# Layer 0's K-tiles moved to the ends of layer 1's tiles, and the embeddings' sort spread out

**Trace summary.** How to read it: one execution, slowest core, us unless ns; L and a number is a source line. 1 busy time by engine, 2 the same in 40 slices (tenths; PEclk the granted TensorE clock), 3 DMA queues, 4 the chain that set the end, 5 groups by cost and what they waited for, 6 DMA issues and landing times.

```text
span 951.8 us, 14370 instructions
## 1 busy us (share of the span) xinstructions
PE 867.6 (91%) x3572; PEld 660.0 (69%) x3572; DVE 760.1 (80%) x2380; ACT 763.3 (80%) x2559; POOL 680.0 (71%) x650
## 2 busy tenths in 40 slices
PE   0326999999999999999999999989999999999997
PEld 0114777777777777767777777767777777777763
DVE  0123798896889999887888999978898899998882
ACT  1316998987888989888888898888888889989852
POOL 6772888786878888885788788865666666676560
PEclk9999999999999999999999999999999999999999
DMA  9045666666666666666666666666566666665430
GB/s 263 12 125 154 153 149 152 144 151 162 149 156 158 149 144 140 155 143 149 158 147 162 160 147 148 140 153 143 145 158 152 147 159 149 140 143 109 84 73 0
DMA packets 57718, 133.84 MB, mean 141 GB/s; under 512 B 8785, under 2 KB 22321, under 8 KB 57538
## 3 DMA queue, kind: packets, MB, share of 16 engines
q0 software_dynamic: 22528, 69.22, 38.8%
q1 hardware_dynamic: 32178, 59.94, 19.6%
q10 hardware_dynamic: 2928, 3.76, 1.3%
HBM read 62.64 MB, written 5.24 MB: 71 GB/s over the span
## 4 chain that ended last, share of the span: by engine, by line
PE 82%; issue 9%; POOL 3%; ACT 2%; DVE 2%; another core or an unknown queue 1%; DMA 1%; POOLq 0%; DVEq 0%; ACTq 0%
PE ya L651 15%; PE ya L652 13%; PE ya L653 13%; PE yd L651 10%; PE yd L652 10%; PE yd L653 10%; PE acc L652 3%; PE acc L651 3%; PE acc L653 3%; ACT scaled L439 1%; POOL quarter L305 1%; PE acc L674 1%; PE ya L750 1%; DVE acc L568 1%
## 5 line engine op out<-in xcount | busy, mean ns | idle before, releaser
L439 ACT ACTIVATE scaled<-ya,emb 128x128 f32<-128x128 f32 x2304 | 645.9, 386 | 91.8 <-PE ya L653 84.1
L568 DVE SCALAR_TENSOR_TENSOR acc<-yd,emb,acc 128x128 f32<-128x128 f32 x1408 | 394.7, 343 | 51.6 <-PE yd L653 51.4
L651 PE MATMUL ya<-w_hi,prev_hi 128*128 128x512 f32 x576 | 243.2, 422 | 11.0 <-DVE prev_lo L534 5.4
L305 POOL TENSOR_TENSOR quarter<-scaled 128x512 f32<-128x512 f32 x128 | 197.9, 1546 | 71.0 <-DMA scaled<-scaled 51.4
L652 PE MATMUL ya<-w_lo,prev_hi 128*128 128x512 f32 x576 | 227.4, 395 | 0.0
L653 PE MATMUL ya<-w_hi,prev_lo 128*128 128x512 f32 x576 | 226.8, 394 | 0.0
L298 POOL DMA_DIRECT2D scaled<-scaled x128 | 117.6, 919 | 119.3 <-ACT scaled L439 112.6
L651 PE MATMUL yd<-w_hi,prev_hi 128*128 128x512 f32 x448 | 176.7, 394 | 1.8 <-DVE pooled_b L587 1.5
L652 PE MATMUL yd<-w_lo,prev_hi 128*128 128x512 f32 x448 | 175.7, 392 | 0.0
L653 PE MATMUL yd<-w_hi,prev_lo 128*128 128x512 f32 x448 | 175.7, 392 | 0.0
L651 PEld LDWEIGHTS ya<-w_hi,prev_hi 128*128 128x128 f32 x576 | 108.6, 189 | 83.0 <-ACT scaled L439 37.8
(11 more groups left out here) (68 smaller groups left out, 719.9 us busy)
## 6 DMA issues: line engine op xcount, KB each, us to landing
scaled<-scaled POOLq DMA_DIRECT2D x128, 512.0 KB, 8.1
xb<-xt_scratch SPq DMA_DIRECT2D x64, 512.0 KB
x<-xt_scratch SPq DMA_DIRECT2D x64, 192.0 KB
xm<-xt_scratch SPq DMA_DIRECT2D x32, 256.0 KB
emb<-in_tbl,idx POOLq DMA_INDIRECT x128, 4.0
scaled<-in_L_rec_filter SPq DMA_DIRECT2D x8, 256.0 KB
xt_scratch<-xt_stage SPq DMA_DIRECT2D x7, 256.0 KB
xt_scratch<-xt_stage SPq DMA_DIRECT2D x9, 128.0 KB
```

What stands on the lines that cost most here:

```text
L305: pool.tensor_tensor(four, piece[:, 0:C], piece[:, C:2 * C], ALU.add).then_inc(quartered, 1)
L439: op = act.activation(scaled[:, tile % PR, C * j + N * i:C * j + N * (i + 1)], ya[:, n % RA, N * i:N * (i + 1)], ACT.Copy, scale=scale_of( ...
L568: dve.scalar_tensor_tensor(after, y_part, scale_of(tile, HB * j + i), before, ALU.mult, ALU.add).then_inc(chained, 1)
L651: pe.matmul(dst, v_hi, m_hi, start=start, stop=False)
```

**Starting point.**

- time, median of 3: 954.28 us (953.75 to 955.1)
- profiled execution, its span: 953.77 us, 951.8 us
- busy share PE, DVE, ACT, POOL: 91%, 80%, 80%, 71%
- chain that ended last: PE 82%, issue 9%, POOL 3%, ACT 2%, DVE 2%
- mean of one: ACT scaling 128x128, ACT high half: 386 ns, 614 ns
- mean of one: DVE add of 128x128, low half, product: 343 ns, 681 ns, 694 ns

**Computes.**

```python
e = stack([tbl_f[ids[:, f]] for f in range(32)], axis=1)      # (512, 32, 32): B, F, D
x0 = prev = e
for W in (filter_0, filter_1):                                # (1, 32*32, 128), (1, 32*128, 128)
    z = einsum('bhd,bmd->bhmd', x0, prev).reshape(b, h*m, d)
    prev = relu(einsum('bpd,pn->bnd', z, W[0])); outs.append(prev)
z = concatenate(outs, axis=1).sum(-1)                         # (512, 256)
h = maximum(concatenate([z, dense_ctx], 1) @ W_top1 + b_top1, 0)
h = maximum(h @ W_top2 + b_top2, 0)
y = h @ W_top3
```

**Modification.** Each of the next chunk's K-tiles now stands behind the last bank of a tile: behind tile 0 K-tile 1, behind tile 1 K-tile 2, behind tile 2 K-tile 3 and the rest, behind tile 3 K-tile 0 of the chunk after. ScalarE's and VectorE's steps for them move accordingly. The sort of the embeddings is cut in four, one piece behind each scaled bank of tile 0, and the two groups of transposes stand at (1, 2) and (2, 2) in place of both ahead of tile 1.

```diff
+        TURNS = ((1, 2), (2, 2))
+        SORT_PARTS = 4
 # ScalarE
-                    if turning and q == 1:
-                        bt = (c + TURN_LEAD) // CPB
-                        act.wait_ge(gathered[bt], 16 * F)
-                        sort_d(bt, slice(0, F))
-                        stage_xt(bt, 0)
-                        stage_xt(bt, 1)
                     for j in range(AQ[q]):
+                        if turning(c) and (q, j) in TURNS:
+                            stage_xt((c + TURN_LEAD) // CPB, TURNS.index((q, j)))
                         scale_bank(c, q, j)
-                        if c + 1 < CHUNKS:
-                            if (q, j) == (0, 2):
-                                split_high(c + 1, 1)
-                            if (q, j) == (1, 1):
-                                split_high(c + 1, 2)
-                            if (q, j) == (1, 3):
-                                split_high(c + 1, 3)
-                            if (q, j) == (2, 3):
-                                prev_high(c + 1)
+                        if turning(c) and q == 0 and j < SORT_PARTS:
+                            bt = (c + TURN_LEAD) // CPB
+                            if j == 0:
+                                act.wait_ge(gathered[bt], 16 * F)
+                            sort_d(bt, slice(F * j // SORT_PARTS, F * (j + 1) // SORT_PARTS))
...
+                        elif j == 0 and (q < 3 and c + 1 < CHUNKS):
+                            split_high(c + 1, q + 1)
+                        if j == 0 and (q == 3 and c + 2 < CHUNKS):
+                            split_high(c + 2, 0)
+                        if (q, j) == (3, 1) and c + 1 < CHUNKS:
+                            prev_high(c + 1)
                         if c + 2 < CHUNKS:
-                            if (q, j) == (2, 0):
+                            if (q, j) == (2, 2):
                                 copy_xm(c + 2)
-                            if (q, j) == (3, 2):
+                            if (q, j) == (3, 3):
                                 small_high(c + 2)
-                            if (q, j) == (3, 4):
-                                split_high(c + 2, 0)
 # VectorE
-                            if (q, j) == (0, 0):
-                                split_low(c + 1, 0)
-                                product(c + 1, 1)
...
-                            if (q, j) == (3, 0):
-                                prev_low(c + 1)
-                            if (q, j) == (3, 1):
-                                add_to_sum0(c + 1)
-                        if c + 2 < CHUNKS and (q, j) == (3, 2):
-                            product(c + 2, 0)
+                        if j == 0 and (q < 3 and c + 1 < CHUNKS):
+                            split_low(c + 1, q + 1)
+                        if j == 0 and (q == 3 and c + 2 < CHUNKS):
+                            split_low(c + 2, 0)
+                        if j == 2 and (q < 2 and c + 1 < CHUNKS):
+                            product(c + 1, q + 2)
+                        if j == 2 and (q >= 2 and c + 2 < CHUNKS):
+                            product(c + 2, q - 2)
+                        if (q, j) == (3, 1) and c + 1 < CHUNKS:
+                            prev_low(c + 1)
+                            add_to_sum0(c + 1)
 # TensorE
                         if tile >= 0 and j < DQ[tile % DC]:
                             bank_d(tile, j)
-                        if c + 1 < CHUNKS:
-                            if (q, j) == (0, 2):
-                                layer0(c + 1, 0)
-                            if (q, j) == (1, 1):
-                                layer0(c + 1, 1)
-                            if (q, j) == (1, 3):
-                                layer0(c + 1, 2)
-                            if (q, j) == (2, 1):
-                                layer0(c + 1, 3)
-                                layer0_rest(c + 1)
+                    if (c, q) == (0, 0):
+                        layer0(1, 0)
+                    if q < 3 and c + 1 < CHUNKS:
+                        layer0(c + 1, q + 1)
+                        if q == 2:
+                            layer0_rest(c + 1)
+                    if q == 3 and c + 2 < CHUNKS:
+                        layer0(c + 2, 0)
```

More of the change, by code:

```diff
@@ L174, in cin_tower, with turning @@
         TURN_LEAD = 3
+        TURNS = ((1, 2), (2, 2))
+        SORT_PARTS = 4
+        def turning(c):
+            return c + TURN_LEAD in [bt * CPB for bt in range(1, BT)]
         def turns_before(c):
@@ L182, in a_number, with turn_number @@
             n = turns_before(c) + A_CHUNK * c + sum(AQ[:q]) + j
-            if c + TURN_LEAD in [bt * CPB for bt in range(1, BT)] and q >= 1:
-                n += 2
-            return n
-        def turn_number(bt):
-            c = bt * CPB - TURN_LEAD
-            return 0 if bt == 0 else turns_before(c) + A_CHUNK * c + AQ[0]
+            if turning(c):
+                n += sum(1 for at in TURNS if at <= (q, j))
+            return n
+        def turn_number(bt, half_of):
+            return half_of if bt == 0 else a_number(bt * CPB - TURN_LEAD, *TURNS[half_of]) - 1
         D_BANKS = [(tile, j) for tile in range(TILES) for j in range(DQ[tile % DC])]
@@ L268, in _ @@
                 if c % CPB == 0:
-                    sp.wait_ge(a_used, turn_number(bt) + 2)
+                    sp.wait_ge(a_used, turn_number(bt, 1) + 1)
                     write_xt(bt, 0, 4)
@@ L401, in stage_xt @@
             def stage_xt(bt, half_of):
-                n = turn_number(bt) + half_of
+                n = turn_number(bt, half_of)
                 act.wait_ge(a_ready, n + 1)
@@ L455, in _ @@
             prev_high(0)
-            copy_xm(1)
-            split_high(1, 0)
-            small_high(1)
             for c in range(CHUNKS):
-                turning = c + TURN_LEAD in [bt * CPB for bt in range(1, BT)]
                 for q in range(DC):
-                    if turning and q == 1:
-                        bt = (c + TURN_LEAD) // CPB
-                        act.wait_ge(gathered[bt], 16 * F)
-                        sort_d(bt, slice(0, F))
-                        stage_xt(bt, 0)
-                        stage_xt(bt, 1)
@@ new lines, in _ @@
+                        if (c, q) == (0, 0):
+                            if j == 0:
+                                copy_xm(1)
+                            if j == 1:
+                                split_high(1, 0)
+                            if j == 2:
+                                split_high(1, 1)
+                            if j == 3:
+                                small_high(1)
+                        elif j == 0 and (q < 3 and c + 1 < CHUNKS):
+                            split_high(c + 1, q + 1)
@@ L598, in _ @@
             product(1, 0)
+            split_low(1, 0)
+            product(1, 1)
             for c in range(CHUNKS + 1):
@@ L609, in _ @@
                                 join_chains(tile)
-                        if c + 1 < CHUNKS:
-                            if (q, j) == (0, 0):
-                                split_low(c + 1, 0)
-                                product(c + 1, 1)
-                            if (q, j) == (0, 2):
-                                split_low(c + 1, 1)
-                                product(c + 1, 2)
-                            if (q, j) == (1, 1):
-                                split_low(c + 1, 2)
-                                product(c + 1, 3)
-                            if (q, j) == (1, 3):
-                                split_low(c + 1, 3)
-                            if (q, j) == (3, 0):
-                                prev_low(c + 1)
-                            if (q, j) == (3, 1):
-                                add_to_sum0(c + 1)
-                        if c + 2 < CHUNKS and (q, j) == (3, 2):
-                            product(c + 2, 0)
+                        if j == 0 and (q < 3 and c + 1 < CHUNKS):
[9 more added lines that the diff above has]
+                            add_to_sum0(c + 1)
                         if tile >= 0 and j == DQ[tile % DC] - 1:
@@ L714, in _ @@
                         break
[L715 to L719, removed]
                     for j in range(max(AQ[q], DQ[tile % DC])):
+                        if turning(c) and (q, j) in TURNS:
+                            bt = (c + TURN_LEAD) // CPB
+                            pe.wait_ge(sorted_d, 2 + SORT_PARTS * bt)
+                            turn_x(bt, TURNS.index((q, j)))
                         if c < CHUNKS and j < AQ[q]:
```

**Predicted.** TensorE was taken to bound the kernel; 954 us less 24 us of chunk stalls and 6 us of sort waits gave 924 us, with 914 to 940 us in 8 of 10 cases.

**After the run.** Run time went down by 3.4%.

| | before | after |
|---|---|---|
| time, median of 4 | 954.69 us (953.75 to 955.5) | 921.75 us (920.9 to 923.19) |
| ratio, 95% interval | | 0.9658 (0.9643 to 0.9673) |
| span of the profiled execution | 951.8 us | 920.0 us |
| busy share PE, DVE, ACT, POOL | 91%, 80%, 80%, 71% | 91%, 81%, 83%, 74% |

The account below looks back on a forecast made before the run.

Parts of the forecast that it names:

- the forecast's mechanism: Between a tile's lone last A bank and the next's first, three layer 0 passes (0.68 us) even out the A banks.
- about 94%: ScalarE and VectorE, 89% and 90% busy before, were to come to about 94%, with TensorE staying the limit.
- The sum: Over the whole kernel, 24 us from the chunks and 6 us from the sort: 954 - 24 - 6 = 924 us.
- What a chunk loses: Where tiles meet, TensorE lost about 0.97 us per chunk of 109 matmuls to waits for ScalarE's scaling.
- Where the rest stays: Of 31 us lost over 32 chunks, 24 return; a short stall was expected only around tile 3.
- The rival: At the K-tile behind tile 3, VectorE is late; TensorE loses 1.5 us per chunk, not 0.97; about 970 us; slower 0.06.
- The sort's term: Of TensorE's three waits for the whole sort, 7.8 us, about 6 go; sort pieces and transposes still cost something.
- Start and tail: The kernel's start and tail were to stay as they were.

**Why the prediction was right, and which steps of it missed.**

**The main cause.** The largest single part of the gain is TensorE's place for each K-tile. In the kernel before, a tile's lone last A bank was followed by the next tile's first, with a ring of two in front of ScalarE, and nearly every tile stalled. Three layer 0 passes (0.68 us) between the two give ScalarE the time. The kernel went from 954.69 to 921.75 us. With TensorE's K-tiles alone moved one bank on, so that two A banks adjoined again, it took 936.45 us, and the waits for ScalarE's scaling went from 10.8 us back to 36.2 us (37.8 us before the change). This was the forecast's mechanism, and its 924 us, by TensorE's pace with and without stalls, came close to 921.75 us. ScalarE and VectorE came to 93% busy from 700 to 800 us, where about 94% was expected.

**The sum: close partly because its errors cancel.** The forecast took 24 us from all chunks, 6 us more from the sort, and nothing from start and tail, 30 us together. In the profiled spans the chunks gave 26.1 us (22.9 us in the 27 ordinary ones and 3.2 us that the three with a turn gain like any other), the turns themselves 8.7 us, and start, first chunk and tail took 3.0 us back: 31.8 us.

**What a chunk loses: right in size, not wholly in place.** About 1 us per chunk was said to be lost where tiles meet; the undisturbed chunks went from 25.8 to 24.7 us. Of the 1.07 us, though, only 0.73 us is the place of the K-tile by itself. Most of the other 0.34 us lay in tile 3 of the kernel before: a stall of about 0.12 us at its third A bank, and one behind its last bank that was about 0.15 us longer than with the K-tiles moved one bank on. Both follow extra steps of ScalarE. The forecast had not priced them, and which of ScalarE's or VectorE's steps it is wasn't tried.

**Where the rest stays: missed.** The forecast expected 7 us to remain in short stalls around tile 3, where ScalarE's extra steps crowd. Apart from the first chunk, the last and those with a turn, TensorE had no wait for ScalarE's scaling at all; from 700 us it issued 442 matmuls in 100 us and was busy throughout. What remained was 6.3 us of the ordinary chunks' length, all up to 605 us and near the 7 us by chance: ten waits for VectorE's low half of layer 0's product. It was late because GpSimd, with gathers, halving transfers and sums in its queue, could not keep the faster pace. With the later gathers left out the kernel took 914.75 us, and every ordinary chunk at most 24.74 us. The rival was that VectorE, by its own load in tile 3, would be late for the K-tile behind that tile. It fell twice: all ten waits stood at the K-tile behind tile 2, and with the same load on VectorE none was left once the gathers were out.

**The sort's term: too small, and wrong in its cause.** About 6 us were to come from spreading sort and transposes. The three chunks with a turn gave 11.9 us, of which 3 times 1.07 us is what any chunk got, so about 8.7 us are the turn's own. Only 2.3 us of them are the spread: with the sort put back whole, both turns ahead of tile 1, the kernel took 925.1 us and each chunk with a turn 27.9 us against 27.1. The larger share, about 6.4 us, came without the spread. TensorE's wait for the sort fell from 2.18 to 1.50 us, by the length of the K-tile that now stands ahead of it, some 2 us in three turns. The rest fits a cost that the forecast had not seen: in the kernel before, TensorE's granted clock fell to 0.52 behind that wait, at some 1.6 us a turn by the longer steps.

**Start and tail: missed by 3 us.** They were said to stay, and were with the first chunk 3.0 us longer together. From 79 to 106 us, around the first chunk, TensorE's weight loads waited 14.3 us in place of 11.9 us: 5.9 us for ScalarE's scaling in place of 4.6, and 1.5 us for the low half in place of 0.7. Where the rest of the 3.0 us lies is open.

**What to carry to other kernels.**

Where a small ring feeds a slower engine, look for the place where two banks for it adjoin, and put there the work that does not use the ring; the wait table by group shows it as many equal short waits. Then ask which other engine's queue sets the pace of what is left: here the part sums of GpSimd, on which VectorE had no wait at all in the kernel before, became the next limit. A wait just ahead of a dense stretch of matmuls can cost more in all than its own length: here 2.18 us of waiting were followed by some 1.6 us lost to a lowered clock.

**What was not expected of the hardware.**

TensorE stood idle for 2.18 us, ran eight small transposes, and waited 0.25 us more; its granted clock then fell to about 0.5 (0.52 at the first turn), and a step took 0.43 us in place of 0.23 until about 221 us. This came at all three turns of the kernel before. With the sort left whole behind a K-tile, 1.50 us idle were followed by the same transposes and wait, and the clock stayed at 1.00 at all three turns. In the lowered stretch eight steps cost about 0.2 us more each, some 1.6 us for one turn. That is the lower of the clock's two levels, 1.2 and 2.4 GHz. The Trainium skill's page "TensorE: Matmul & The Clock Gate", Part 1, says that the throttled level is the default and activity lifts it, and gives start-to-start times of 426.7 and 215.7 ns for 512 columns. The trace's 0.43 us agrees with the first; its 0.226 us at full clock is some 10 ns above the second, and for this kernel the measured step counts.
